# A tuned state-space and channel-mixing kernel whose opening tiles and last tile get instruction orders of their own

### What does this kernel compute?

```python
def mixer(x):                                  # 512 channels, 128 states
    delta = softplus(x @ Wdelta + bdelta)
    a = clip(cumsum(-softplus(A) * delta, axis=1), -20, 20)
    B = delta * (x @ Wb + bb) * exp(-shift_by_one(a))
    h = exp(a) * cumsum(B, axis=1)
    return h @ Wc + bc + x @ Wd + bd

def channel_mixer(x):
    prev = shift_by_one(x)
    r = sigmoid((mu_r * x + (1 - mu_r) * prev) @ W_r.T)
    k = (mu_k * x + (1 - mu_k) * prev) @ W_k.T
    return r * (square(relu(k)) @ W_v.T)

x = x + layernorm(mixer(layernorm(x)))
x = x + layernorm(channel_mixer(layernorm(x)))
```

### What was edited?

The opening (tile 0 and step 1) and the end (step 15 and the channel mixing of tile 15) become programs of their own on every engine, with each operation in a written place. Weights d, K, R and V are split in four pieces each; ScalarE now rounds the high part of all weights, VectorE takes the low parts of delta, b, d and c, GpSimd those of K, R and V. The transfers of the opening are issued in another order. Three of tile 1's four x products stand ahead of K of tile 0. Each weight has a semaphore of its own for its low parts, which the first product with that weight waits on. The first norm of tile 0 is scaled one block at a time. The orders of steps 2 to 14 are kept. The core of the diff:

```diff
         def run(eng, first, step, last):
             first()
-            step(1, 1, 0, True)
             with eng.Fori(1, NT // 2 - 1) as i:
-                step(2 * i, 0, i, True)
-                step(2 * i + 1, 1, i, True)
-            step(NT - 2, 0, NT // 2 - 1, True)
-            step(NT - 1, 1, NT // 2 - 1, False)
+                step(2 * i, 0, i)
+                step(2 * i + 1, 1, i)
+            step(NT - 2, 0, NT // 2 - 1)
             last()
...
-        SPLITS = [0, 1, 2, 3]
-        KRV = [(wk_hi, wk_lo), (wr_hi, wr_lo), (wv_hi, wv_lo)]
+        SPLIT = {0: (wdelta_hi, wdelta_lo), 1: (wb_hi, wb_lo), 2: (wd_hi, wd_lo), 3: (wc_hi, wc_lo),
+                 6: (wk_hi, wk_lo), 7: (wr_hi, wr_lo), 8: (wv_hi, wv_lo)}
...
+        def part(n, c):
+
+            hi, lo = SPLIT[n]
+            if n in (0, 1):
+                return STAGED[n], hi[:, :, :].rearrange("p c n -> p (c n)"), lo[:, :, :].rearrange("p c n -> p (c n)")
+            if n == 3:
+                return STAGED[n], hi[:, :], lo[:, :]
+            return STAGED[n][:, c, :], hi[:, c, :], lo[:, c, :]
...
+            def first():
+                load_block(0)
+                load_block(1)
+                load_vectors()
+                load_block(2)
+                load_weight(0)
+                load_weight(1)
+                load_block(3)
+                load_x(1, 0)
+                load_weight(2)
+                load_weight(3)
+                load_weight(5)
+                load_weight(6)
+                load_weight(4)
+                load_weight(8)
+                load_weight(7)
+                load(0, 0, 0)
+                move_xT(2)
+                load(1, 1, 0)
...
             def first():
-                pe.wait_ge(s_ident, 2)
-                for tb in range(TB):
-                    t1(0, tb)
-                pe.wait_ge(s_wsplit, 2)
-                proj(0)
-                pe.wait_ge(s_wsplit, 3)
+                t1(0, 0)
+                t1(0, 1)
+                t1(0, 2)
+                t1(0, 3)
+                proj_z(0)
+                proj_b(0)
                 att_x(0, 0)
                 att_x(0, 1)
-                pe.wait_ge(s_wsplit, 4)
+                t1(1, 0)
+                att_x(0, 2)
+                t1(1, 1)
                 att_h(0, 0)
                 att_h(0, 1)
-                att_x(0, 2)
                 att_h(0, 2)
-                t1(1, 0)
-                t1(1, 1)
+                t1(1, 2)
                 att_x(0, 3)
+                t1(1, 3)
                 att_h(0, 3)
-                t1(1, 2)
-                t1(1, 3)
-                proj(1)
+                proj_z(1)
+                att_x(1, 1)
+                proj_b(1)
                 t2(0, 0)
                 t2(0, 1)
-                pe.wait_ge(summed, 4)
-                att_x(1, 0)
                 t2(0, 2)
                 t2(0, 3)
-                att_x(1, 1)
-
-            def step(t, par, j, more):
+                att_x(1, 2)
+                att_x(1, 0)
+                k_product(0, 0)
+                k_product(0, 1)
+                att_h(1, 0)
+                att_h(1, 1)
+                k_product(0, 2)
+                k_product(0, 3)
+                att_h(1, 2)
+                att_x(1, 3)
+                att_h(1, 3)
+                r_product(0, 0)
+                r_product(0, 1)
+                r_product(0, 2)
+                t2(1, 0)
+                t2(1, 1)
+                r_product(0, 3)
+                v_product(0, 0)
+                t2(1, 2)
+                t2(1, 3)
+                v_product(0, 1)
+                v_product(0, 2)
+                v_product(0, 3)
...
             def last():
                 u = NT - 1
-                k_product(u)
-                for tb in range(TB):
-                    r_product(u, tb, xT_hi, xT_lo)
-                for tb in range(TB):
-                    v_product(u, tb, after_att=False)
+                proj_z(NT - 1)
+                att_x(NT - 1, 0)
+                k_product(NT - 2, 0)
+                k_product(NT - 2, 1)
+                proj_b(NT - 1)
+                k_product(NT - 2, 2)
+                att_x(NT - 1, 1)
+                k_product(NT - 2, 3)
+                att_h(NT - 1, 0)
+                att_h(NT - 1, 1)
+                att_x(NT - 1, 2)
+                att_h(NT - 1, 2)
+                att_x(NT - 1, 3)
+                att_h(NT - 1, 3)
+                r_product(NT - 2, 0)
+                r_product(NT - 2, 1)
+                r_product(NT - 2, 2)
+                v_product(NT - 2, 0)
+                t2(NT - 1, 0)
+                t2(NT - 1, 1)
+                r_product(NT - 2, 3)
+                t2(NT - 1, 2)
+                t2(NT - 1, 3)
+                v_product(NT - 2, 1)
+                v_product(NT - 2, 2)
+                v_product(NT - 2, 3)
+                k_product(u, 0)
+                k_product(u, 1)
+                k_product(u, 2)
+                k_product(u, 3)
...
-            def weight_hi(n):
-                act.wait_ge(s_w[6 + n], 16)
-                nc.scalar.copy(KRV[n][0][:, :, :], STAGED[6 + n]).then_inc(s_krv_hi, 1)
-
-            def first():
-                act.preload_act_table_set("natural_log_exp_and_others")
-                for tb in range(TB):
-                    xn_block(0, 0, tb)
-                for tb in range(TB):
-                    xT_hi_block(0, tb)
+            def weight_hi(n, c):
+                act.wait_ge(s_w[n], 16)
+                staged, hi, lo = part(n, c)
+                nc.scalar.copy(hi, staged).then_inc(s_whi[n], 1)
+
+            def a_softplus():
                 act.wait_ge(s_asoft, 1)
                 nc.scalar.activation(a_tmp[:, 0:1], a_tmp[:, 0:1], ACT.Exp).then_inc(s_asoft, 1)
                 act.wait_ge(s_asoft, 2)
                 nc.scalar.activation(a_tmp[:, 0:1], a_tmp[:, 0:1], ACT.Ln, bias=1.0).then_inc(s_asoft, 1)
-                load_exp_log()
+
+            def first():
+                weight_hi(1, 0)
+                weight_hi(0, 0)
+                xn_block(0, 0, 0)
+                xn_block(0, 0, 1)
+                xT_hi_block(0, 0)
+                xn_block(0, 0, 2)
+                xT_hi_block(0, 1)
+                xn_block(0, 0, 3)
+                xT_hi_block(0, 2)
+                xT_hi_block(0, 3)
+                weight_hi(2, 0)
+                weight_hi(2, 1)
+                weight_hi(2, 2)
+                weight_hi(2, 3)
+                a_softplus()
                 softplus_exp_log(0)
-                weight_hi(0)
+                weight_hi(3, 0)
+                weight_hi(6, 0)
+                weight_hi(7, 0)
+                xn_block(1, 1, 0)
                 decay(0)
-                weight_hi(1)
-                weight_hi(2)
-                for tb in range(TB):
-                    xn_block(1, 1, tb)
+                xn_block(1, 1, 1)
+                xn_block(1, 1, 2)
...
+            def weight_lo(n, c):
+                dve.wait_ge(s_whi[n], c + 1)
+                staged, hi, lo = part(n, c)
+                v.tensor_tensor(lo, staged, hi.bitcast(F32), ALU.subtract).then_inc(s_wlo[n], 1)
...
             def first():
...
+                constants()
+                ln1_first(0)
+                ln1_first(1)
+                ln1_first(2)
+                ln1_first(3)
+                a_clamp()
+                xT_lo_block(0, 0)
+                xT_lo_block(0, 1)
+                weight_lo(0, 0)
+                xT_lo_block(0, 2)
+                xT_lo_block(0, 3)
+                ln1_stats(1, 1, 0, 0)
+                weight_lo(2, 0)
+                weight_lo(2, 1)
+                weight_lo(1, 0)
+                softplus_clamp(0)
+                weight_lo(2, 2)
+                ln1_stats(1, 1, 0, 1)
+                weight_lo(2, 3)
+                a_negative()
+                ln1_stats(1, 1, 0, 2)
+                ln1_stats(1, 1, 0, 3)
                 decay_sum(0, 0)
+                mix_col0(0, 0, 0)
                 decay_steps(0)
+                weight_lo(3, 0)
                 input_term(0)
-                dve.wait_ge(s_xl[1], 16)
-                ln1_block(1, 1, 0)
+                bias_sum()
                 recurrence(0, 0)
                 state_split(0, 0)
-                dve.wait_ge(s_bias, 1)
-                for tb in range(1, TB):
-                    ln1_block(1, 1, tb)
-                att_sum(0, 0, 0, 0)
-                att_stats(0, 0, 0)
-                att_sum(0, 0, 0, 1)
-                att_stats(0, 0, 1)
                 xT_lo_block(1, 0)
                 xT_lo_block(1, 1)
+                att_sum(0, 0, 0, 0)
+                att_sum(0, 0, 0, 1)
+                att_stats(0, 0, 0)
+                att_sum(0, 0, 0, 2)
+                xT_lo_block(1, 2)
+                att_stats(0, 0, 1)
+                att_stats(0, 0, 2)
+                att_sum(0, 0, 0, 3)
+                xT_lo_block(1, 3)
+                att_stats(0, 0, 3)
                 att_add(0, 0, 0)
```

(262 more changed lines are left out.)

428 lines of the change are left out of this document (254 added, 174 removed).

### Where does the old version spend its time?

The page is one execution under the profiler, slowest core; times in us unless marked ns, Lnnn a source line. Parts: engine busy times, 40 slices in busy tenths (PEclk is TensorE's granted clock), DMA queues, the critical chain, the costliest instruction groups (busy, mean ns, idle before and its releaser), DMA issues.

```text
span 939.6 us, 12452 instructions
## 1 busy us (share of the span) xinstructions
PE 897.5 (96%) x3936; PEld 720.6 (77%) x3936; DVE 764.5 (81%) x1384; ACT 571.9 (61%) x913; POOL 298.9 (32%) x478
## 2 busy tenths in 40 slices
PE   5768999999999999999999999999999999999986
PEld 4556787888788887888778887888878888788865
DVE  6858798797979879797997979799797979978673
ACT  4356665757756565775657567565766756575551
POOL 1451242323224232332413223242322423232242
PEclk9978999999999999999999999999999999999998
DMA  8010314031131403114131321413122141201011
GB/s 324 1 45 9 83 45 90 1 85 51 51 83 45 77 12 80 54 47 87 45 50 39 76 58 45 89 45 45 44 70 64 45 89 45 46 1 45 1 45 46
DMA packets 136728, 54.06 MB, mean 58 GB/s; under 512 B 119168, under 2 KB 119168, under 8 KB 136192
## 3 DMA queue, kind: packets, MB, share of 16 engines
q1 hardware_dynamic: 136704, 53.76, 21.9%
HBM read 22.29 MB, written 16.78 MB: 42 GB/s over the span
## 4 chain that ended last, share of the span: by engine, by line
PE 74%; DVE 15%; DVEq 4%; issue 3%; ACT 2%; POOL 1%; DMA 0%; SPq 0%; POOLq 0%; ACTq 0%
PE av L245 13%; PE av L247 12%; PE av L246 12%; PE kr L245 9%; PE kr L247 9%; PE kr L246 9%; DVEq L631 4%; DVE mixf L712 2%; DVE mix_lo L716 2%; DVE cum L666 2%; PE bb L298 1%; PE zb L298 1%; PE zb L245 1%; PE zb L246 1%; PE zb L247 1%
## 5 line engine op out<-in xcount | busy, mean ns | idle before, releaser
L934 POOL TENSOR_TENSOR smalls<-smalls 128x2 f32<-128x2 f32 (+2 forms) x116 | 37.0, 319 | 558.3 <-DVE smalls L632 558.3
L712 DVE SCALAR_TENSOR_TENSOR mixf<-x1T,vecs,mixf 128x512 f32<-128x512 f32 x128 | 92.3, 751 | 74.2 <-ACT mixf L477 74.2
L630 DVE BATCH_NORM_STATS2 smalls<-x 128x6 f32<-128x512 f32 x192 | 129.8, 676 | 3.6 <-DMA x<-in_x_dram 3.0
L468 ACT ACT_TABLE_LOAD x15 | 19.2, 1283 | 151.4 <-PE kr L247 151.4
L245 PE MATMUL kr<-mix_hi,wk_hi 128*128 128x512 f32 x256 | 103.0, 402 | 6.4 <-issue 4.9
L247 PE MATMUL kr<-mix_hi,wk_lo 128*128 128x512 f32 x256 | 102.4, 400 | 0.0
L246 PE MATMUL kr<-mix_lo,wk_hi 128*128 128x512 f32 x256 | 102.3, 400 | 0.0
L245 PE MATMUL av<-wv_hi,ka_hi 128*128 128x512 f32 x256 | 102.2, 399 | 0.0
L245 PE MATMUL av<-wd_hi,xT_hi 128*128 128x512 f32 x256 | 101.5, 397 | 0.0
L246 PE MATMUL av<-wd_lo,xT_hi 128*128 128x512 f32 x256 | 101.3, 396 | 0.0
L247 PE MATMUL av<-wd_hi,xT_lo 128*128 128x512 f32 x256 | 101.0, 395 | 0.0
(11 more groups left out here) (130 smaller groups left out, 2011.1 us busy)
## 6 DMA issues: line engine op xcount, KB each, us to landing
x<-in_x_dram SPq DMA_DIRECT2D x15, 1024.0 KB, 5.3
out_dram<-x SPq DMA_DIRECT2D x15, 1024.0 KB, 4.3
xTs<-xn SPq DMA_DIRECT2D x224, 64.0 KB, 2.3
x<-in_x_dram SPq DMA_DIRECT2D x4, 256.0 KB, 3.6
x<-in_w_d_dram SPq DMA_DIRECT2D x1, 1024.0 KB, 6.5
x<-in_w_k_dram SPq DMA_DIRECT2D x1, 1024.0 KB, 10.9
sig<-in_w_r_dram SPq DMA_DIRECT2D x1, 1024.0 KB, 12.8
xTs<-in_w_v_dram SPq DMA_DIRECT2D x1, 1024.0 KB, 14.8
```

Of the source, the lines that this page charges most:

```text
L630: v.bn_stats(stats[:, kind, tb % 2, :], in_ap).then_inc(bn[kind], 1)
L712: v.scalar_tensor_tensor(mixed, x1T[:, :, c, :], mu, mixed, ALU.mult, ALU.add).then_inc(mixf_done, 1)
```

### What were the times without the change?

| what | value |
|---|---|
| median of 3 runs | 941.99 us (941.78 to 942.31) |
| the profiled execution | 941.44 us, its span 939.6 us |
| TensorE busy | 897.5 us, 96% of the span |
| VectorE busy | 764.5 us, 81% |
| ScalarE busy | 571.9 us, 61% |
| GpSimd busy | 298.9 us, 32% |
| TensorE busy in 300 to 860 us | 559.42 of 560 us |
| TensorE busy in 45 to 50 us | 0.00 of 5 us |
| bytes moved by transfers | 54.06 MB |

### What was predicted before the run?

The prediction took TensorE to bound the kernel in the loop, with gains only where it waits before and behind it: 942.0 - 15.2 (opening) - 1.5 (end) = about 925.5 us, range 919 to 933.

### Did it help?

Change in run time: -2.3%.

The kernel after takes 920.48 us (919.59 to 920.82), the one before 942.15 us in the same session: a ratio of 0.9768, 95% interval 0.9751 to 0.9785, or 21.7 us. The profiled executions differ by 20.6 us, 919.0 against 939.6 us of span. The work of TensorE is the same 3936 instructions.

A forecast was written before the change was run, and what follows sets the result against it.

The forecast's parts named there:

- the 4.9 us: Opening: TensorE's wait ahead of K of tile 0, 4.9 us, counted among the waits the new order can fill.
- the forecast's rival: ScalarE and VectorE queues: one late weight piece or norm holds back everything behind it, about 946 us; chance of slower 0.03.
- The waits that can be filled, 18.2 us: Opening 150 us: TensorE waits of 7.0 (tile 1's delta projection), 6.3 (h) and 4.9 us (K of tile 0) can be filled.
- the 7.0 us ahead of tile 1's projection: Opening: TensorE's wait at tile 1's delta projection for the low part of the transposed x, 7.0 us, counted as fillable.
- 6 us come back as new waits at the serial chains of norm, mixing and h: Opening: serial chains before tile 0's second transposes, K and R return 6 us as new waits of 1 to 3 us each.
- The first wait of 7.9 us stays: Opening: the 7.9 us ahead of the first transposes stays, as x must be loaded and normalised first.
- 3 us from the pace of the products: Opening: fewer pauses bring 15 slow products from 0.43 to 0.24 us each, giving 3 us.
- The end, half of 3.0 us, because three V products are put ahead of K: End: last tile's K waits, 1.6 and 1.4 us, get three V products in front; half counted, 1.5 us.
- The loop gives nothing: Loop: it keeps its orders and TensorE bounds the kernel there, so no gain is expected.

The follow-up runs named there:

- run 16: Not a follow-up run: part of "each of them run 16 times", which says how often the scan instructions behind the medians 0.49, 0.69 and 1.28 us were executed.

### Why was the prediction right, and where its steps missed?

The forecast was about 925.5 us (its terms add up to 925.3), between 919 and 933; the kernel took 920.5 us. The direction held and so did the place, with most of the gain in the opening, some in the end and none in the loop. The gain came out 5 us larger than forecast. By the traces, the opening's waits gave 2.6 us more than forecast, the pace 1.6 and the end 2.0; against that, the start came 1.8 us later and the stretch behind the last product grew by 0.6.

**The main cause** is that, in the opening, TensorE's queue and those of the engines that feed it were set in one common order: while tile 0's scan (VectorE's running sums over the tokens) and norms run, TensorE has other products in front, and their operands have been made by then. Neither half does it alone. The kernel before with TensorE's new opening order took 947.1 us, 5.9 us more than without it. The kernel after with TensorE's old opening order took 942.7 us, 22.2 us more than with the new one, although it keeps the new end: it gave back the waits (18.9 us of idle time in the opening instead of 4.8) and the slow products. With both, 920.5 us. In the trace the opening is 17.6 us shorter: 14.8 us of waits, 4.6 us of pace, less 1.8 us of a later start.

The waits went in two ways. Two were filled. The low part of tile 0's h was ready later than before (34.3 instead of 32.2 us), and yet TensorE waited 0.2 us for it instead of 4.1, as x products and transposes stood in front of it. K's operands came 8.1 us behind the start of tile 0's last transposes, 8.7 us before the change, but two x products of tile 1 now stand between the two, where one stood, and the 4.9 us are gone. The third went because its operands came sooner: the same products stand ahead of tile 1's projection as before, but the last low part of tile 1's transposed x ended at 42.5 instead of 51.2 us.

Each queue is worked from its front. The Trainium skill says so of the chip in "PSUM — Partial Sum Buffer", section "Engine vs sequencer instructions": the queues of ScalarE, VectorE and GpSimd are strict FIFO, and TensorE's products start and complete in program order. The trace agrees: with TensorE's old order put back, VectorE stood still for 7.8 us at tile 1's low part, with the sums of tile 0 behind it. The waits that the forecast's rival feared, of everything queued behind one late operation, come up there, where only half of the queues have the new order.

Step by step:

- *The waits that can be filled, 18.2 us.* Right in size. TensorE's idle time from the first projection on was 19.6 us before; the list had left out some short ones. The waits for h and for K were filled with other products; the 7.0 us ahead of tile 1's projection went by earlier operands.
- *6 us come back as new waits at the serial chains of norm, mixing and h.* Near in sum, and in part by luck: 4.8 us of idle time are left in that stretch. Tile 0's second transposes wait 2.0 us, h of tile 1 0.8, R 0.2 and K not at all; 1.4 us are what is left of the old wait ahead of tile 1's projection, which the forecast took to be gone.
- *The first wait of 7.9 us stays.* Wrong: it became 10.4 us, and the first projection came 1.8 us later. The change puts two weight roundings ahead of the first norm on ScalarE, and they wait for weight b until 8.4 us. With the norm of the first two blocks put ahead of them, the projection started at 14.15 us, 2.6 us sooner, of which up to 0.8 us can be the loads of that execution (with the same start as the change, other kernels began it at 15.9 and 16.2 us). Here a late weight piece held back what was queued behind it, as the forecast's rival had it; it cost some 2 us, and the rival needed all of the 18.2 us back and more.
- *3 us from the pace of the products.* Undersized: 4.6 us. The granted clock of the opening rose from 0.90 to 0.98. By the timelines, 37 products of the opening stood 0.42 or 0.43 us apart before and 15 after, so that 22 came to run at the short pace, and not the 15 of the forecast. After a pause of 1.9 us ahead of tile 0's third transpose, for example, six products in a row stood that far apart in the kernel after, at a granted clock of 0.50 (55.99 to 58.55 us), the level of 1.2 GHz; those behind them stood 0.23 us apart at 1.00, the level of 2.4 GHz. The Trainium skill describes this in "TensorE: Matmul & The Clock Gate", section "What's actually happening": a gate passes a part of the 2.4 GHz pulses, by how busy TensorE has been. The trace agrees with two such levels: 0.43 and 0.23 us between the same products are close to a factor of two.
- *The end, half of 3.0 us, because three V products are put ahead of K.* Wrong in its mechanism, and too small: the end gave 3.5 us. Four V products stood there before, three do now. The two waits went whole (3.1 us of idle time to none) because the gates, statistics and norms of tile 14 left the way of tile 15's mixing on ScalarE and VectorE, which now ends 7.7 instead of 12.6 us behind the last transpose. With those two queues alone reordered at the end, and TensorE's order as before, the end up to the last product took 89.4 us instead of 92.0, the kernel 939.7 us against 941.5, and 0.5 us of the waits was left. That leaves 0.9 us of the end's gain, 0.5 of them that wait; the rest stays open.
- *The loop gives nothing.* Right: 717.53 and 717.49 us.

Spreading the weight pieces over ScalarE's queue is a part of the opening's gain, not an extra: with the rounding of K, R and V, still in pieces, gathered where it had stood, the kernel took 928.9 us, 8.4 us more than the change. The gathered rounding stood ahead of tile 1's norm, and TensorE waited 5.1 us at tile 1's first transposes.

A single move brings part of a wait only. With the last two parts of tile 1's transposed x moved ahead of tile 0's norm in the kernel before, the 7.0 us wait fell to 2.3 us, a new one of 2.2 us came up behind it, and the kernel took 939.2 us against 941.5.

What isn't settled: the sum of the parts of the opening. The runs show that both halves and the spread pieces are needed, not how many of the 17.6 us belong to each, since each depends on the others. The half of the feeding engines is more than an order, too: the order of the loads, the engine that rounds each weight, a semaphore for each weight and the first norm's scaling block by block came with it, and none of them was tried alone. The 22.2 and 8.4 us compare medians of different sessions, between which the kernel before differs by 0.6 us. The profiled executions explain 20.6 us of the 21.7 us between the medians.

### What carries over to other kernels?

In a stretch that is not repeated, a wait of the busiest engine can be a place in another engine's queue: follow the releaser to its engine and look at what stood ahead of it there. Set all the queues of such a stretch in one order, so that no engine's front instruction needs what another engine makes only later; a new order on one engine alone can cost more than it brings (here 947.1 instead of 941.2 us), so the halves of such a change can't be judged one by one. For waits near the end, look first at what can leave the way of the last operand, before anything is moved in front of the waiting engine.

### What did the runs show of the hardware?

- The new opening no longer asks for a table set by name ahead of its first Exp and Ln, and ScalarE loads a table at each change between the two: five loads between 18 and 48 us (a sixth, at 61.89 us, is asked for by name again). Before the change, the two loads behind the first one and up to 62 us, at 14.10 and 58.28 us, were both asked for by name, and Ln followed Exp without one. ScalarE's timeline of the kernel after:

```profile
22.60 0.64 ACT L506 ACTIVATE soft<-soft 128x512 f32<-128x512 f32 x1 [1.78 <-DVE soft L885]
23.26 1.28 ACT L508 ACT_TABLE_LOAD   x1
24.55 0.63 ACT L508 ACTIVATE soft<-soft 128x512 f32<-128x512 f32 x1
```

  The Trainium skill gives about 1283 ns for a load and some 1380 ns of drain on top ("ScalarE: Activation LUTs", section "What ACT_TABLE_LOAD costs"). The load's 1.28 us agree; the drain doesn't show here, as the load starts 0.02 us behind the end of Exp and Ln 0.01 us behind the load's. In the opening the loads cost nothing that shows: TensorE waited 0.2 us for h of tile 0.
- The closing stretch is 0.58 us longer after the change. GpSimd's power for the last block took 1.01 us there and 0.55 us before, which is 0.46 of the 0.58 us. VectorE was working on two additions at that time (912.50 to 913.92 us, the power from 913.32); before, its addition had ended at 934.33 us, ahead of the power at 934.46. Whether that is the cause wasn't tried.
- VectorE was slowed beside GpSimd in the opening before. While GpSimd made K's low parts (23.88 to 29.93 us), three steps of tile 0's scan took 1.16, 1.67 and 1.83 us on VectorE; the medians of the same instructions, each of them run 16 times, are 0.49, 0.69 and 1.28. In the kernel after GpSimd starts its first low part at 35.43 us, behind that scan, and the three take 0.49, 0.69 and 1.28 us. That is 2.2 us on the way to h. It isn't what removed the 4.1 us wait for h: with GpSimd's new place kept and TensorE's old opening order put back, TensorE waited 3.8 us for h.
